# The dt bias as a row of a matmul, relu and ln(1+e) added in one VectorE instruction, a longer lag for y, and output stores issued by ScalarE

### Which function is being tuned?

```python
# four directions k; 256 channels, 16 states, L = 65536 positions
x_dbl = einsum('bkdl,kcd->bkcl', xs, x_proj_w)
dts, Bs, Cs = split(x_dbl, [8, 24], axis=2)
dts = einsum('bkrl,kdr->bkdl', dts, dt_proj_w)
delta = softplus(dts + dt_proj_b)                 # dt
for each position:                                # the scan
    h = exp(dt * A) * h + (dt * u) * B
    y = sum over the 16 states of h * C
y = y + u * D
...
# output: the four directions' y summed, layer norm, gate, projection, residual
y = (y - mu) * rsqrt(var + eps) * ln_w + ln_b
out = x + (y * silu(z)) @ W_out.T
```

### What does the change do?

The bias of dt becomes a ninth row of dt's weight matrix, and the row of ones that it multiplies is put into `xd` by the bias operand of the copy that makes `xd`. VectorE then makes dt, max(v, 0) + ln(1 + e), in one instruction per half at step 7, where before it made the relu at step 5 and GpSimd the sum; GpSimd makes dt*u at step 8 instead of 7. B's transposes and copy move a step or two, the states whose input term VectorE makes are 1, 3 and 10 instead of 1, 8 and 11, and y is summed 6 states behind instead of 5. In the output phase SyncE only loads (y's two parts ahead of x1), and ScalarE issues each tile's store behind the silu of the third tile after it.

```diff
...
     PIECES = NS // QS
-    LAG = 5
+    LAG = 6
     ROW_DT, ROW_B, ROW_C, ROWS = 0, 32, 64, 80
...
-    WAYS = "SVSSSGSSVSSVSSSS"
+    WAYS = "SVSVSGSSSSVSSSSS"
     by_scalar = [n for n in range(NS) if WAYS[n] == "S"]
...
     by_rows = sb("by_rows", [ROW_B + NS, DIRS * 2 * P])
-    dtw = by_rows[ROW_DT:ROW_DT + R, :].rearrange("r (k s p) -> r k s p", k=DIRS, s=2)
+    dtw = by_rows[ROW_DT:ROW_DT + R + 1, :].rearrange("r (k s p) -> r k s p", k=DIRS, s=2)
+    one_row = sb("one_row", [ROWS, 1])
     sel = by_rows[:, 0:PER_V * P].rearrange("r (v p) -> r v p", p=P)
-    dtb, Dk = sb("dtb", [P, DIRS, 2]), sb("Dk", [P, DIRS, 2])
+    Dk = sb("Dk", [P, DIRS, 2])
     D_both, Dd = sb("D_both", [P, 2, 2]), sb("Dd", [P, 2, 2, P])
...
     weights_zeroed, weights_loaded = sem("weights_zeroed"), sem("weights_loaded")
+    row_zeroed = sem("row_zeroed")
     built, A_built, D_built = sem("built"), sem("A_built"), sem("D_built")
...
     xd_made, xd_copied, dtraw_made = sem("xd_made"), sem("xd_copied"), sem("dtraw_made")
-    absed, relued, softplus_step = sem("absed"), sem("relued"), sem("softplus_step")
+    absed, softplus_step = sem("absed"), sem("softplus_step")
     dt_made, du_made = sem("dt_made"), sem("du_made")
...
     block = es.enter_context(nc.Block())
-    WEIGHT_DMAS = 3 * 2 * DIRS + 4
+    WEIGHT_DMAS = 3 * 2 * DIRS + 1 + DIRS + 2
...
     @block.sync
     def _(sp):
...
                     sp.dma_start(xp[:, k, half, to:to + many], rows[:, of:of + many]).then_inc(weights_loaded, 16)
-        sp.dma_start(dtw[:, :, :, :], w["dt_w"]).then_inc(weights_loaded, 16)
-        for here, there in ((dtb, w["dt_b"]), (Dk, w["D"]), (A, w["A_log"])):
+        sp.dma_start(dtw[0:R, :, :, :], w["dt_w"]).then_inc(weights_loaded, 16)
+        with nc.allow_non_contiguous_dma("the bias of dt as a row, once"):
+            for k in range(DIRS):
+                sp.dma_start(dtw[R:R + 1, k, :, :], w["dt_b"].rearrange("p k s -> k s p")[k:k + 1, :, :])\
+                  .then_inc(weights_loaded, 16)
+        for here, there in ((Dk, w["D"]), (A, w["A_log"])):
             sp.dma_start(here[:], there).then_inc(weights_loaded, 16)
...
         def load_u(tile):
...
     @block.gpsimd
     def _(pool):
         nc.gpsimd.memset(xp[:, :, :, :], 0.0).then_inc(weights_zeroed, 1)
+        nc.gpsimd.memset(one_row[:, :], 0.0).then_inc(row_zeroed, 1)
+        pool.wait_ge(row_zeroed, 1)
+        nc.gpsimd.affine_select(out=one_row[:, :], in_=one_row[:, :], compare_op=ALU.not_equal, fill=1.0,
+                                base=-R, pattern=[[0, 1]], channel_multiplier=1).then_inc(row_zeroed, 1)
         build_identity(pool, nc, ident, built, 0)
...
-        def make_dt(tile):
-            wait(pool, softplus_step, tile.upto(2, 2))
-            wait(pool, relued, tile.upto(2, 2))
-            nc.gpsimd.tensor_tensor(dt[:, tile.j, :, :], dt[:, tile.j, :, :], spl[:, :, :], ALU.add).then_inc(dt_made, 1)
-
         def make_du(tile):
-            wait(pool, dt_made, tile.upto(1, 1))
+            wait(pool, dt_made, tile.upto(2, 2))
             wait(pool, u_loaded[tile.j], tile.turns())
...
                     make_bT(*there)
-                if tile.after() and n == 7:
-                    make_dt(tile.after())
+                if tile.after() and n == 8:
                     make_du(tile.after())
...
         first = ScanTile(0, 0, 0, NT, T)
-        make_dt(first)
         make_du(first)
...
         act.wait_ge(built, 2)
+        act.wait_ge(row_zeroed, 2)
         act.wait_ge(D_summed, 1)
...
             wait(act, C_stored[tile.j], tile.turns(-16))
-            nc.scalar.activation(xd[:, tile.j, :], f_ps[0:ROWS, 0, :], ACT.Copy).then_inc(xd_copied, 1)
+            nc.scalar.activation(xd[:, tile.j, :], f_ps[0:ROWS, 0, :], ACT.Identity, bias=one_row[:, :])\
+              .then_inc(xd_copied, 1)
...
         def absolute(tile, half):
             wait(act, dtraw_made, tile.upto(2, half + 1))
-            wait(act, dt_made, tile.upto(1, 0))
-            nc.scalar.activation(spl[:, half, :], f_ps[:, half, :], ACT.Abs, bias=dtb[:, tile.k, half:half + 1])\
-              .then_inc(absed, 1)
+            wait(act, dt_made, tile.upto(2, half - 1))
+            nc.scalar.activation(spl[:, half, :], f_ps[:, half, :], ACT.Abs).then_inc(absed, 1)
...
         def softplus(tile, stage):
...
         def decay(tile, n):
             if n == 0:
-                wait(act, dt_made, tile.upto(1, 1))
+                wait(act, dt_made, tile.upto(2, 2))
             wait(act, scanned[1], tile.upto(NS, n + 1 - ND))
...
-        def rectify(tile, half):
-            wait(dve, absed, tile.upto(2, half + 1))
+        def make_dt(tile, half):
+            wait(dve, softplus_step, tile.upto(2, 2))
             wait(dve, dA_made, tile.upto(NS, -NS))
-            nc.vector.tensor_scalar(dt[:, tile.j, half, :], f_ps[:, half, :], dtb[:, tile.k, half:half + 1], 0.0,
-                                    ALU.add, ALU.max).then_inc(relued, 1)
+            wait(dve, du_made, tile.upto(1, -1))
+            nc.vector.scalar_tensor_tensor(out=dt[:, tile.j, half, :], in0=f_ps[:, half, :], scalar=0.0,
+                                           in1=spl[:, half, :], op0=ALU.max, op1=ALU.add).then_inc(dt_made, 1)
...
         def copy_BT(tile):
...
-        front = {5: (lambda t: rectify(t, 0), lambda t: rectify(t, 1)), 8: (copy_BT,)}
+        front = {7: (lambda t: make_dt(t, 0), lambda t: make_dt(t, 1)), 9: (copy_BT,)}
...
         def body(tile):
...
                 wait(pe, dBu_made, tile.upto(PER_V, early_V - PER_V))
-            nc.tensor.matmul(f_ps[:, half, :], dtw[:, tile.k, half, :], xd[ROW_DT:ROW_DT + R, tile.j, :],
+            nc.tensor.matmul(f_ps[:, half, :], dtw[:, tile.k, half, :], xd[ROW_DT:ROW_DT + R + 1, tile.j, :],
                              start=True, stop=True).then_inc(dtraw_made, 1)
...
         def turn_B(tile):
-            wait(pe, relued, tile.upto(2, 1))
+            wait(pe, dt_made, tile.upto(2, 1))
             for c in range(CH):
...
             elif tile.after():
-                wait(pe, relued, tile.upto(2, 4))
+                wait(pe, dt_made, tile.upto(2, 4))
             nc.tensor.matmul(B_ps, sel[ROW_B:ROW_B + NS, at, :], xd[ROW_B:ROW_B + NS, tile.j, :],
...
         front = {0: (lambda t: project(t, 0),), 1: (lambda t: project(t, 1),),
-                 RAW_AT: (lambda t: raw_dt(t, 0), lambda t: raw_dt(t, 1)), 7: (turn_B,),
+                 RAW_AT: (lambda t: raw_dt(t, 0), lambda t: raw_dt(t, 1)), 8: (turn_B,),
                  11: (lambda t: turn_du(t, 0), lambda t: turn_du(t, 1))}
...
         def body(tile):
...
         def load(t):
-            wait(sp, z_made, t.upto(1, 1 - J))
-            wait(sp, out_made, t.upto(1, 1 - J))
-            sp.dma_start(x1[:, t.j, :].rearrange("p (y x) -> p y x", x=P),
-                         x1_dram[:, rows(t, 1), columns(t, 1)]).then_inc(x1_loaded[t.j], 16)
             wait(sp, y_made, t.upto(1, 1 - J))
...
               .then_inc(yb_loaded[t.j], 16)
-
-        def store(t):
-            wait(sp, res_made, t.upto(1, 1))
-            sp.dma_start(out.rearrange("y x c -> x y c")[columns(t), rows(t), :], res[:, t.j, :, :])\
-              .then_inc(stored[t.j], 16)
-
-        def body(t):
-            if not is_last(t, tiles):
-                load(t.moved(1))
-            if back(t, 2):
-                store(back(t, 2))
-
-        load(Tile(0, 0, J))
-        for_tiles(sp, tiles, J, body, alone=2)
-        for j in (J - 2, J - 1):
-            store(Tile(tiles // J - 1, j, J))
-        for j in range(J):
-            sp.wait_ge(stored[j], tiles // J * 16)
+            wait(sp, z_made, t.upto(1, 1 - J))
+            wait(sp, out_made, t.upto(1, 1 - J))
+            sp.dma_start(x1[:, t.j, :].rearrange("p (y x) -> p y x", x=P),
+                         x1_dram[:, rows(t, 1), columns(t, 1)]).then_inc(x1_loaded[t.j], 16)
+
+        for_tiles(sp, tiles, J, load, alone=2)
...
     @block.gpsimd
     def _(pool):
...
+        def store(t):
+            wait(act, res_made, t.upto(1, 1))
+            act.dma_start(out.rearrange("y x c -> x y c")[columns(t), rows(t), :], res[:, t.j, :, :])\
+               .then_inc(stored[t.j], 16)
+
         def body(t):
             silu(t)
+            if back(t, 3):
+                store(back(t, 3))
             if back(t, 1):
...
         affine(Tile(tiles // J - 1, J - 1, J))
+        store(Tile(tiles // J - 1, J - 3, J))
         for j in (J - 2, J - 1):
             copy_out(Tile(tiles // J - 1, j, J))
+            store(Tile(tiles // J - 1, j, J))
+        for j in range(J):
+            act.wait_ge(stored[j], tiles // J * 16)
...
```

### What does the profiler show before the change?

One profiled execution on the slowest core, in us unless ns is written; L12 is line 12 of the kernel. 1 busy time (PEld: TensorE's weight loads), 2 busy tenths in 40 slices (PEclk: granted clock), 3 DMA queues, 4 the chain that ended last, 5 costly groups with the idle time before them and its releaser, 6 DMA issues. The chain is left out here.

```text
span 29764.7 us, 562864 instructions
## 1 busy us (share of the span) xinstructions
PE 24920.1 (84%) x162116; PEld 19486.1 (65%) x162116; DVE 26870.6 (90%) x27371; ACT 25418.4 (85%) x50927; POOL 23476.4 (79%) x10972
## 2 busy tenths in 40 slices
PE   7999778888888888888888888888888888888855
PEld 4666337777777777777777666666666666666644
DVE  6999779999999999999999999999999999999955
ACT  6777359999999999999999999999999999999922
POOL 2111029999999999999999999999999999999933
PEclk8999889999999999999999999999999999999977
DMA  4111433333333333333333333333333333333344
GB/s 158 38 39 39 130 128 114 114 114 114 114 114 114 115 113 114 113 113 113 113 113 117 122 125 122 123 123 121 124 124 124 121 123 122 122 123 122 122 138 137
DMA packets 1633655, 3419.43 MB, mean 115 GB/s; under 512 B 261608, under 2 KB 853992, under 8 KB 1624688
## 3 DMA queue, kind: packets, MB, share of 16 engines
q1 hardware_dynamic: 1609328, 3243.56, 32.3%
q0 software_dynamic: 23552, 168.85, 1.4%
HBM read 2890.26 MB, written 521.67 MB: 115 GB/s over the span
## 5 line engine op out<-in xcount | busy, mean ns | idle before, releaser
L1237 POOL TENSOR_TENSOR sc_hC<-sc_h,sc_Cb 128x1024 f32<-128x1024 f32 x8192 | 19175.1, 2379 | 1371.5 <-DVE sc_h L1387 1369.5
L1387 DVE TENSOR_TENSOR_SCAN sc_h<-sc_dA,sc_h,sc_b_ps 128x512 f32<-128x512 f32 x16256 | 19359.4, 1258 | 192.6 <-issue 100.1
L1321 ACT ACTIVATE sc_bT_s<-sc_duT,sc_BT 128x256 f32<-128x256 f32 x24576 | 10438.4, 499 | 1286.4 <-PE sc_b_ps L1473 1274.8
L1310 ACT ACTIVATE sc_dA<-sc_dt,sc_A 128x512 f32<-128x512 f32 x16384 | 10722.4, 713 | 53.0 <-DVE sc_h L1387 50.9
L1494 PE MATMUL sc_y_ps<-sc_ident,sc_hC 128*128 128x128 f32 x65536 | 9277.8, 293 | 235.4 <-DVE sc_yo L1398 155.7
L1473 PE MATMUL sc_b_ps<-sc_ident,sc_bT_s 128*128 128x128 f32 x49152 | 7477.2, 292 | 1788.4 <-DVE sc_h L1387 1638.5
L1473 PEld LDWEIGHTS sc_b_ps<-sc_ident,sc_bT_s 128*128 128x128 f32 x49152 | 5815.2, 148 | 4531.0 <-DVE sc_h L1387 3311.6
L1494 PEld LDWEIGHTS sc_y_ps<-sc_ident,sc_hC 128*128 128x128 f32 x65536 | 8319.7, 153 | 337.9 <-issue 156.0
L1485 PE MATMUL sc_f_ps<-sc_xd,sc_by_rows 16*128 16x512 f32 x3072 | 1948.5, 717 | 1276.3 <-DVE sc_dt L1357 1275.5
L1373 DVE TENSOR_TENSOR sc_b_ps<-sc_du,sc_f_ps 128x1024 f32<-128x1024 f32 x1536 | 1887.9, 1229 | 333.0 <-issue 125.1
L400 POOL TENSOR_TENSOR at_inverse_wide<-at_inverse,at_ones 128x128 f32<-128x128 f32 x512 | 205.4, 401 | 2073.9 <-DVE at_inverse L634 2073.9
(11 more groups left out here) (157 smaller groups left out, 21696.9 us busy)
## 6 DMA issues: line engine op xcount, KB each, us to landing
sc_Cb<-C_scratch SPq DMA_DIRECT2D x4096, 512.0 KB, 3.6
sc_u<-u_scratch SPq DMA_DIRECT2D x512, 512.0 KB, 3.8
y_scratch<-sc_yo SPq DMA_DIRECT2D x512, 512.0 KB, 3.3
sc_yp<-y_scratch SPq DMA_DIRECT2D x256, 512.0 KB, 4.0
u_scratch<-cv_us POOLq DMA_DIRECT2D x32, 2048.0 KB, 7.1
u_scratch<-cv_uc POOLq DMA_DIRECT2D x32, 2048.0 KB, 6.6
ou_ya<-y_scratch SPq DMA_DIRECT2D x128, 512.0 KB, 4.5
ou_yb<-y_scratch SPq DMA_DIRECT2D x128, 512.0 KB, 5.2
```

The source lines that it names most:

```text
L1237: nc.gpsimd.tensor_tensor(hC[:, n % NH, :, :], h[:, n, :, :], Cb[:, piece % NC, n % QS, :].unsqueeze(1).to_broadcast([P, 2, T]), ALU.mult)\
L1310: ins = nc.scalar.activation(dA[:, n % ND, half, :], dt[:, tile.j, half, :], ACT.Exp, scale=A[:, tile.k, half, n:n + 1])
L1321: ins = nc.scalar.activation(bT_s[:, (tile.j * PER_S + at) % 2, c, :], duT[:, tile.j, c, :], ACT.Copy, scale=BT[:, tile.j, c, n:n + 1])
L1387: nc.vector.tensor_tensor_scan(tile.along(h[:, n, half, :]), tile.along(dA[:, n % ND, half, :]), tile.along(b_ps[:, n % 2, half, :]), star ...
```

### How long did it take before?

| | us |
|---|---|
| time, median of 3 (lowest to highest) | 29805.52 (29801.41 to 29816.37) |
| the profiled execution: its own time | 29766.44 |
| the profiled execution: span | 29764.7 |
| busy: PE (TensorE) | 24920.1 (84%) |
| busy: DVE (VectorE) | 26870.6 (90%) |
| busy: ACT (ScalarE) | 25418.4 (85%) |
| busy: POOL (GpSimd) | 23476.4 (79%) |

### Did it help?

Faster: a run takes 3.7% less time than it did.

| | before | after |
|---|---|---|
| time, median of 4 (lowest to highest), us | 29810.94 (29801.41 to 29860.45) | 28721.1 (28718.56 to 28735.62) |
| ratio, 95% interval | | 0.9633 (0.9619 to 0.9648) |
| span of the profiled execution, us | 29764.7 | 28715.8 |
| last copy of y of the scan phase starts at, us | 28307.00 | 27697.33 |
| from there to the end (output phase), us | 1457.7 | 1018.5 |

The first scan starts within 3 us of the same time in both traces, so of the 1049 us that the span lost, 610 lie in the scan phase (1.19 us in each of 512 tiles) and 439 in the output phase (3.43 us in each of 128).

The account below looks back on a forecast made before the run. The prediction took VectorE to bound the scan, idling mainly before the copy of y. It summed 720 us from the scan and 250 from the output stage to 970, less 60 for friction: 28,900 us, range 28,550 to 29,350.

Parts of the forecast that it names:

- What bounds the scan: Scan stage: VectorE sets the pace, busy 4719 of 5000 us; nearly all early idle time is before the copy of y.
- Why the sums come late: Scan stage: TensorE's last sum waits behind GpSimd's backlogged state-5 product, so the copy of y waits 2.25 us a tile.
- GpSimd's load: Scan stage: GpSimd, busy 4720 us, is too full; the change takes the dt addition, 2374 ns a tile, off it.
- What comes next: Scan stage: ScalarE begins to hold VectorE when tiles come faster, so 1.4 of 2.25 us a tile is gained.
- the scan term: Scan stage: 1.4 us saved a tile, 720 us over 512 tiles.
- The way to a slower kernel that the prediction named: Scan: moved VectorE states and later dt cost 1 us a tile more than saved; 30,300 us; chance of slower 0.08.
- VectorE's work: Scan stage: making dt joins the VectorE instruction that did the relu, 734 ns a half; work stays about the same.
- The output phase: Output stage: loads stop queueing behind a store needing an older tile's result; 11.4 us a tile becomes 9.4.
- The sum: Whole kernel: scan and output gains make 970 us, less 60 us for friction; predicted time 28,900 us.
- the output term: Output stage: loads starting about a tile earlier save 250 us over 128 tiles.
- the 60 us taken off for friction: Whole kernel: 60 us subtracted from the 970 us gain for friction that could not be placed.

### Why was the prediction right on the sum and wrong on the cause in the scan?

The main cause, first. The kernel became 1090 us faster by the medians (ratio 0.9633) for two reasons. In the scan phase (610 us by the traces) VectorE hardly waits any more before it copies y out of PSUM: in the first two directions 2.16 us a tile before and 0.18 after. The larger lever for that is the lag: with y summed 6 states behind and nothing else changed the kernel took 29315.51 us and the scan phase was 460 us shorter, while all the rest of the change at the old lag shortened that phase by 41 us only. In the output phase (439 us) the loads of y no longer stand in SyncE's order behind x1's wait for the output four tiles back; with only that order of loads put back the phase lost 360 of the 439 us.

- **What bounds the scan.** The prediction said that VectorE sets the pace and that its idle time lies at the copy of y. Right: after the change VectorE is 97% busy (4853.89 of 5000 us), and that one wait fell from 243.2 to 26.3 us in 10 to 15 ms.
- **Why the sums come late.** This step failed. The prediction blamed GpSimd, full with the dt addition, whose product for state 5 TensorE needs before the last sum. That the product is late is one of two things, and they overlap. TensorE works in its program's order, and at lag 5 the matmuls for the raw dt of the next tile (its dt before the absolute value, the exp and the ln; 1.98 us at the full clock, 3.78 us in a stretch mostly at the lower level) stand ahead of state 5's transposes and the last sum too. With the whole change but the lag TensorE no longer waited for GpSimd's product, but the copy's wait stayed at 1.85 us and the kernel took 29248.07 us. With the raw dt's matmuls moved behind the last sum in the kernel before, GpSimd's product still held the sum: the wait was 2.55 us and the kernel slower, 30111.89 us. With both out of the way the wait was 0.03 us (6.3 us in 201 tiles) at lag 5, and the kernel took 28459.36 us. The change took GpSimd's product out of the way and left the raw dt where it was; that lag 6 hides the raw dt behind one more scan is read from the program's order.
- **GpSimd's load.** The prediction took the product to be late because GpSimd is full. The runs do not bear that out. With an instruction of the same length put back on GpSimd at lag 6, a step later than the addition had stood, GpSimd was as full as before (8726 of 9000 us in 6 to 15 ms, 8514 before), and TensorE still had no wait for the product there, where the kernel before had 130.8 us and the kernel with the lag alone 129.2. That run lost 210 us (28930.97 us), all in the later two directions, and there too without a wait of that kind worth naming (0.8 us); the copy's wait rose only from 0.38 to 0.51 us a tile of the 0.8 us that a tile lost. So the load costs something, by a path that was not found. The rest of the change brings 41 us in the scan phase at lag 5 and 150 us (610 less 460) at lag 6. By the count of scans the 150 lie in the first two directions (45.9 to 45.3 us a tile), where the instruction put back cost nothing, so they can be had without taking the load off; which part brings them stays open.
- **What comes next.** The prediction let ScalarE hold VectorE once tiles come faster, and took 1.4 of the 2.25 us a tile. Right in kind: of the 1.98 us that the wait lost in the first two directions, a tile got 1.1 us shorter (46.4 to 45.3 us by the count of scans), and the scans wait 144.1 us in 6 to 15 ms, where they had no wait, 89.4 us of it for ScalarE's decay. The size over all tiles is 1.19 us against 1.4, so the scan term was 610 us and not 720. The way to a slower kernel that the prediction named, new waits of 1 us a tile more than the wait saved, did not come: these are 0.73 us a tile.
- **VectorE's work.** Said to stay about the same, and it did: 43.9 us a tile before and after. The merged instruction takes 675 ns a half where the relu took 734.
- **The output phase.** That the loads of y queue behind something they do not need was right; what they queue behind was named wrongly, and the size was off: 250 us forecast, 439 measured, since a tile takes 8.0 us and not the 9.4 estimated, a figure that no run showed. The prediction named the store. With the stores on ScalarE and x1 still loaded first the phase gained only 79 of the 439 us: x1's wait for the output four tiles back holds the loads of y in the same way (10.8 us a tile, against 11.4 before and 8.0 after). The Trainium skill, "DMA: Bandwidth & Descriptors", section "Issuing engines are not separate DMA queues", says that issuing from several engines only saves the sequencer's time. The trace comes near that: the 79 us are 0.62 us a tile, and the issue of one store on SyncE took 0.40 us in the kernel before.
- **The sum.** 910 us forecast, 1090 measured by the medians (1049 between the two traced executions). The scan term was 110 us too large, the output term 190 us too small, and the 60 us taken off for friction did not show. The errors partly cancel, so that the sum came so near is in part luck: the larger part of each term came by a cause that the prediction did not name or named second.

### What carries over to other kernels?

When an engine waits for the last of a chain of sums, list what stands ahead of that sum in the order of the engine that makes it. Work for the next tile, put there because it fitted, may cost more than the work of the engine that looks full: here the place of the raw dt, moved together with ScalarE's absolute value of it, was worth 789 us at lag 5 (29248.07 to 28459.36 us), and GpSimd's extra instruction 210 us at lag 6. Two things that arrive equally late hide each other, so taking one away shows little (41 us of the scan phase here); look for the second before giving up the first. And do not take a full engine for a late one: GpSimd filled up again was not late. For loads, the first wait in the issuing engine's order holds everything behind it (360 us here): put the load whose buffer comes free early ahead of the one that waits for the end of the pipeline.

### What did the runs show of the hardware that was not expected?

In the output phase some VectorE instructions take far longer when they meet GpSimd's addition. After the change this reaches the multiplication ou_vs: always 1224 to 1227 ns before, it now has a median of 1226 and a longest of 3345 ns, 1676 ns in the mean. Two parts of the timeline, VectorE's and then GpSimd's, show the meeting:

```profile
28299.99 3.03 DVE L1666 TENSOR_TENSOR ou_vs<-ou_v,ou_sz 128x1024 f32<-128x1024 f32 x1 [0.98 <-ACT ou_v L1742]
28302.94 0.37 DVE L1648 BATCH_NORM_AGGREGATE ou_mv<-ou_moments 128x2 f32<-128x6 f32 x4
...
28309.24 2.35 DVE L1652 TENSOR_SCALAR ou_var<-ou_mv 128x4 f32<-128x4 f32 x1
```

```profile
28299.58 2.35 POOL L1620 TENSOR_TENSOR ou_y<-ou_ya,ou_yb 128x1024 f32<-128x1024 f32 x1 [2.31 <-DMA ou_yb<-y_scratch]
...
28309.21 2.35 POOL L1620 TENSOR_TENSOR ou_y<-ou_ya,ou_yb 128x1024 f32<-128x1024 f32 x1 [4.28 <-DMA ou_yb<-y_scratch]
```

ou_vs ends 1.09 us after GpSimd's instruction, near its own length of 1.22, and ou_var, 0.17 us at its median, ends with it. The timing is as if VectorE were held until GpSimd was through, at a mean cost of 0.45 us a tile for ou_vs. ou_var met the addition before the change too (longest 2355 ns there). It goes the other way as well: at 28042.85 us ou_vs starts first and takes its 1.23 us, and the addition that starts at 28043.07 takes 3.21 us where its median is 2.35. The Trainium skill, "GPSIMD Engine Reference", section "8. Key points", says that GpSimd shares its SBUF interfaces with VectorE, with contention for VectorE instructions in a 2-port mode or with two SBUF inputs; ou_vs has two SBUF inputs, and the trace agrees with its 3.03 us. No run here took the meeting away, so what it costs the whole is not known.
